# Row factors of an FFN quantisation made column by column with scalars

## The diff under test

Each instruction on a 128x2 tile with a second tensor becomes two instructions on single columns of 128x1, with a constant or a scalar for each row in place of the second tensor. The clamp, the scale and both factors are changed; the maximum and the inverse are not. `fq_v` counts 10 steps a batch where it counted 6, and the waits follow.

```diff
-        fq_v, xr_a, xq_g = sig("fq_v", 6), sig("xr_a", TT), sig("xq_g")
+        fq_v, xr_a, xq_g = sig("fq_v", 10), sig("xr_a", TT), sig("xq_g")
...
 def quantised(f):
-    act.wait_ge(fq_v.sem, fq_v.at(f, 4))
+    act.wait_ge(fq_v.sem, fq_v.at(f, 6))
...
 def gate_tanh(f, i):
-        act.wait_ge(fq_v.sem, fq_v.at(f, 6))
+        act.wait_ge(fq_v.sem, fq_v.at(f, 10))
...
 def row_max_bounded(f):
     dve.wait_ge(fq_v.sem, fq_v.at(f, 1))
-    dve.scalar_tensor_tensor(fs[:, 1, :], fs[:, 0, :], 1e-5, fs[:, 0, :], ALU.max, ALU.max).then_inc(fq_v.sem, 1)
+    for t in range(TT):
+        dve.tensor_scalar(fs[:, 1, t:t + 1], fs[:, 0, t:t + 1], 1e-5, None, ALU.max).then_inc(fq_v.sem, 1)
 def row_inverse(f):
-    dve.wait_ge(fq_v.sem, fq_v.at(f, 2))
+    dve.wait_ge(fq_v.sem, fq_v.at(f, 3))
     dve.reciprocal(fs[:, 2, :], fs[:, 1, :]).then_inc(fq_v.sem, 1)
 def row_scale(f):
-    dve.wait_ge(fq_v.sem, fq_v.at(f, 3))
-    dve.scalar_tensor_tensor(fs[:, 3, :], fs[:, 2, :], -254.0, minus_half[:, 0:TT], ALU.mult, ALU.mult)\
-        .then_inc(fq_v.sem, 1)
+    dve.wait_ge(fq_v.sem, fq_v.at(f, 4))
+    for t in range(TT):
+        dve.tensor_scalar(fs[:, 3, t:t + 1], fs[:, 2, t:t + 1], 127.0, None, ALU.mult).then_inc(fq_v.sem, 1)
 def row_factors(f):
-    dve.wait_ge(fq_v.sem, fq_v.at(f, 2))
+    dve.wait_ge(fq_v.sem, fq_v.at(f, 3))
     wait(dve, th_a, f - 1, 4)
-    dve.scalar_tensor_tensor(fs[:, 5, :], fs[:, 1, :], w_gu[:, 3:4], minus_half[:, 0:TT], ALU.mult, ALU.mult)\
-        .then_inc(fq_v.sem, 1)
-    dve.scalar_tensor_tensor(fs[:, 4, :], fs[:, 1, :], w_gu[:, 1:2], fs[:, 1, :], ALU.mult, ALU.mult)\
-        .then_inc(fq_v.sem, 1)
+    for t in range(TT):
+        dve.tensor_scalar(fs[:, 5, t:t + 1], fs[:, 1, t:t + 1], w_gu[:, 3:4], -0.5, ALU.mult, ALU.mult)\
+            .then_inc(fq_v.sem, 1)
+    for t in range(TT):
+        dve.tensor_scalar(fs[:, 4, t:t + 1], fs[:, 1, t:t + 1], w_gu[:, 1:2], fs[:, 1, t:t + 1], ALU.mult,
+                          ALU.mult).then_inc(fq_v.sem, 1)
...
 def inner_max(f, t):
-    dve.wait_ge(fq_v.sem, fq_v.at(f, 6))
+    dve.wait_ge(fq_v.sem, fq_v.at(f, 10))
```

## The computation

```python
def _act_quant(x):
    scale = 127.0 / jnp.clip(jnp.max(jnp.abs(x), axis=-1, keepdims=True), 1e-05)
    xq = jnp.clip(jnp.round(x * scale), -128.0, 127.0) / scale
    return x + jax.lax.stop_gradient(xq - x)

def _bitlinear(x, w):
    return jnp.einsum('bsi,oi->bso', _act_quant(x), _weight_quant(w))

gate = jax.nn.silu(_bitlinear(x, w_gate))
up = _bitlinear(x, w_up)
return _bitlinear(gate * up, w_down)
```

## Baseline

| | before |
|---|---|
| time, median of 3 runs | 715.84 us (715.34 to 716.31) |
| the profiled execution's own time | 711.05 us |
| its span | 709.3 us |
| TensorE matmul busy | 614.1 us (87%) |
| VectorE busy | 618.5 us (87%) |
| ScalarE busy | 566.2 us (80%) |
| GpSimd busy | 506.6 us (71%) |

### One profiled run, no edit

The page is one execution under the profiler, slowest core; times in us unless marked ns, Lnnn a source line. Parts: engine busy times, 40 slices in busy tenths (PEclk is TensorE's granted clock), DMA queues, the critical chain, the costliest instruction groups (busy, mean ns, idle before and its releaser), DMA issues. The chain is left out here.

```text
span 709.3 us, 16642 instructions
## 1 busy us (share of the span) xinstructions
PE 614.1 (87%) x4892; PEld 451.7 (64%) x4892; DVE 618.5 (87%) x2387; ACT 566.2 (80%) x1189; POOL 506.6 (71%) x781
## 2 busy tenths in 40 slices
PE   5578999999999999999999998999999979784642
PEld 4365676777768686867677675868676757552311
DVE  4466788999999999999999999999999999885853
ACT  3157978999898989888889988998989878966431
POOL 4176696969877887878888888888778865744322
PEclk9989999999999999999999999999999999997865
DMA  6999873465646462736556663846353641221101
GB/s 200 155 227 180 110 135 61 82 113 121 106 88 107 102 118 59 134 55 110 85 93 73 143 98 65 145 76 111 75 120 56 117 79 41 51 61 46 44 16 44
DMA packets 106104, 69.20 MB, mean 98 GB/s; under 512 B 47200, under 2 KB 106016, under 8 KB 106016
## 3 DMA queue, kind: packets, MB, share of 16 engines
q1 hardware_dynamic: 106016, 68.14, 53.0%
HBM read 28.73 MB, written 4.26 MB: 47 GB/s over the span
## 5 line engine op out<-in xcount | busy, mean ns | idle before, releaser
L1854 DVE CUSTOM_DVE_ANT_0 sc<-pS,bias 128x256 f32<-128x256 f32 x512 | 194.7, 416 | 26.9 <-PE pS L291 22.3
L1040 POOL TENSOR_SCALAR sc<-sc,mx 128x256 f32<-128x256 f32 x336 | 167.6, 511 | 12.1 <-DVE mx L1854 11.6
L1317 ACT ACTIVATE pr<-pT 128x512 f32<-128x512 f32 x256 | 147.5, 602 | 11.9 <-PE pT L309 10.9
L309 PE MATMUL pT<-ident,sc 128*128 128x128 f32 x1024 | 148.6, 275 | 7.0 <-ACT pr L1317 3.7
L309 PEld LDWEIGHTS pT<-ident,sc 128*128 128x128 f32 x1024 | 119.1, 142 | 26.2 <-issue 10.4
L291 PE MATMUL pS<-ks,qs 96*128 96x256 bf16 x512 | 93.1, 278 | 22.5 <-DVE mx L1854 16.6
L1305 ACT ACTIVATE sc<-sc,mx 128x256 f32<-128x256 f32 x176 | 84.1, 514 | 6.9 <-DVE mx L1854 6.9
L291 PEld LDWEIGHTS pS<-ks,qs 96*128 96x128 bf16 x512 | 44.5, 99 | 53.6 <-DVE mx L1854 31.9
L326 PE MATMUL pO<-pr,va 128*32 128x256 f32 x1024 | 68.5, 385 | 0.5 <-ACT oT L1327 0.5
L1007 POOL TENSOR_TENSOR rs<-ve,minus_half 128x2 f32<-128x2 f32 x48 | 34.3, 715 | 44.0 <-DVE ve L1885 43.7
L1062 POOL TENSOR_SCALAR hq<-h 128x512 bf16<-128x512 f32 x64 | 38.6, 621 | 30.7 <-ACT h L1516 28.7
(11 more groups left out here) (291 smaller groups left out, 1680.8 us busy)
## 6 DMA issues: line engine op xcount, KB each, us to landing
qs<-parts SPq DMA_DIRECT2D x96, 128.0 KB, 4.6
ks<-parts SPq DMA_DIRECT2D x96, 128.0 KB, 5.2
mb<-mrows SPq DMA_DIRECT2D x16, 512.0 KB, 3.9
xin<-in_x SPq DMA_DIRECT2D x16, 256.0 KB, 4.6
xb<-in_x SPq DMA_DIRECT2D x16, 256.0 KB, 3.4
cx<-in_ctx SPq DMA_DIRECT2D x32, 128.0 KB, 2.1
out<-hq SPq DMA_DIRECT2D x16, 256.0 KB, 2.3
bias<-in_L_attn_pos_bias SPq DMA_DIRECT2D x4, 768.0 KB, 8.0
```

What stands on the lines that cost most here:

```text
L309: ins = pe.transpose(bank[:, kt * S + t * P:kt * S + t * P + P], sc[:, s % RING, t, kt * P:kt * P + P], ident[:])
L1040: ins = pool.tensor_scalar(sc[:, s % RING, t, :], sc[:, s % RING, t, :], -1.0, mx[:, s % RING, t:t + 1], ALU.mult, ALU.add)
L1317: act.activation(flat(pr[:, s % RING, :, :]), pT[s % 2][:, :], ACT.Exp, scale=-1.0)\
L1854: dve.tensor_tensor_reduce(out=sc[:, s % RING, t, :], in0=pS[s % 2][:, t * S:t * S + S], in1=bias[:, s, t * P:t * P + S][:, ::-1], scale=1 ...
```

## Expected

VectorE, busy for 87% of the span, was taken to bound the kernel, with TensorE as busy in the middle. About half of a 4.5 to 8 us VectorE saving kept gave 712.4 us, range 707.5 to 717.0 us.

## On the chip

Run time went down by 0.71%.

| | before | changed |
|---|---|---|
| time, median of 8 runs each | 715.59 us (713.3 to 718.16) | 710.42 us (707.76 to 713.15) |
| ratio, 95% interval | | 0.9929 (0.9902 to 0.9956) |
| profiled execution, its span | 711.05 us, 709.3 us | 711.37 us, 709.6 us |
| VectorE busy | 618.5 us | 614.4 us |

A forecast was written before the change was run, and what follows sets the result against it.

The forecast's parts named there:

- the clamp waits for GpSimd: At the row maxima's clamp on VectorE: it averages 766 ns against 147 ns, one lasting 1.97 us until GpSimd's TENSOR_TENSOR ended.
- The saving on VectorE: Four instructions costing 26.7 us over 16 batches become columns taking perhaps 19 us; it saves 4.5 to 8 us.
- the share of it that is kept: Over the whole kernel, about half of VectorE's saving shortens the time, because TensorE is as busy.
- the price of the factors: The 64 columns reading a scalar from memory were put at about 200 ns each, an estimate, 12.8 us together.
- the rule for the wait: A VectorE instruction with two tensors waits for GpSimd's two-tensor instruction; single columns with scalars show no such stretch, mean 147 ns.
- time taken out of VectorE pulls in the scores: VectorE's fixed order carries score work and row factors, so time removed can pull in later scores, though TensorE limits how much.
- The last batch: At the kernel's last batch nothing contends, and the added columns lengthen the chain by some tenths of a us.
- The strongest way to the other side: Waits only move to VectorE's next two-tensor instruction; 64 more instructions add 9.4 us, half on the path: 720.5 us; slower 0.18.

## Review

### Why the prediction was right, and where its steps missed

The forecast was 712.4 us with a range from 707.5 to 717.0, and the change measured 710.42 us: faster, as forecast, and by 5.2 us where 3.4 were expected. The step that the clamp waits for GpSimd came out. The saving on VectorE, the share of it that is kept, the price of the factors and half of the rule for the wait missed.

**The main cause.** The clamp of the row maxima, an instruction 128x2 wide with a second tensor, was held on VectorE while GpSimd was in instructions of its own: 12.3 us in 16 clamps, up to 1.97 us for one, where single columns with a constant take 3.4 us and none over 155 ns. The scale next to it would have taken the wait up. With the clamp alone changed, the kernel came to 0.9962 of before, and the scale rose from 3.4 to 8.6 us. With clamp and scale changed, it came to 0.9917, as much as the whole change run beside it (0.9920). With all but the clamp changed, it stayed at 0.9995. The clamp alone ran on another chip than clamp and scale, and their intervals just meet (0.9946 to 0.9977 and 0.9884 to 0.9949); what parts them is the time of twelve batches of equal work, which fell by 2.8 us with the clamp alone and by 4.4 us with both. Over twelve batches of the middle, in which VectorE is busy 97% of the time, the same work took 419.2 us before and 414.3 us after, and VectorE's busy time in it fell from 406.78 to 402.31 us.

**What bounds the kernel.** The step that time taken out of VectorE pulls in the scores held. The step that only about half of the saving would be kept, because TensorE is as busy, missed: within the middle stretch 4.9 us came back for 4.47 us of VectorE. TensorE was busy there for 401.75 of 419.2 us, less than VectorE's 406.78, and it stayed at 401.51 us when the stretch became shorter.

**The saving on VectorE.** Between 4.5 and 8 us were expected of the four steps themselves. Their busy times add up to 26.7 us before and 19.1 us after (3.4 + 3.4 + 5.2 + 7.1), so 7.6 us less; that neighbouring columns overlap, two of 146 ns taking 0.21 us together, is counted in them. But the running maximum of the memory attention (`mm<-am`), which comes behind them, rose from 14.1 to 20.2 us, and the forecast's sum left that out. Two instructions further on fell, one from 8.3 to 7.0 us (`am<-mm,cs`) and one from 5.1 to 4.1 us (`nrm<-cv`). Together these give 3.8 us less, and over the whole span VectorE's busy time fell by 4.1 us. So the saving was put too high and the share of it that is kept too low. That these two errors partly cancelled was luck.

**Why the clamp waits.** The step said that an instruction of VectorE with two tensors waits for GpSimd's two-tensor instruction. That was half of it. In the trace of before, 13 of the 16 clamps ran beside GpSimd instructions. They took 206 to 1966 ns, and each ended 2 to 21 ns after one of those instructions did; the three clamps with none beside them took 161 or 162 ns. A clamp 128x2 wide with a constant and no second tensor was held as long, 829 ns in the mean and 1.95 us at the longest, and brought no gain (ratio 1.0012, 0.9999 to 1.0025). Single columns with a second tensor were held too, up to 1.94 us, and made the kernel slower (1.0031). Of the four forms of the clamp only the single column without a second tensor passed freely: in the changed kernel 26 of the 32 ran beside GpSimd instructions, and none took over 155 ns. Two columns alone do not make an instruction wait either: the reciprocal, 128x2 with one tensor, took at most 167 ns there, and one of 0.17 us lay wholly within GpSimd's `xb`.

The Trainium skill, "SBUF — State Buffer", section "Who interferes with whom", names two kinds of VectorE instruction, one with two SBUF inputs and one in a 2-port mode, as those that contend with GpSimd for a port pair held for a whole instruction. By that rule the traces agree on which clamps waited; they go beyond it on how long, as six of the 13 outlasted the GpSimd instruction that they met first and ended with a later one. The Trainium skill, "Advanced Engine Details and Errata", section "2x-2p Requirements", wants the most major non-unit dimension even in source and destination, or odd, over 1 and equal in both, for a 2-port mode; that a tensor of 128x2 waited and one of 128x1 did not agrees with it, though no run here shows the mode itself.

Nor need GpSimd's instruction have two tensors: in the trace of before, one clamp lasted from 424.30 to 426.25 us; GpSimd's two-tensor instruction beside it (`xb`) ended at 425.32, and one-tensor instructions followed there (`sc`, one of which ended at 426.24). No run here changed GpSimd's own instructions; that they are what holds the clamp is read from these times.

**The factors.** Their columns were put at about 200 ns, an estimate given without a row. Those with one scalar from memory took 203 ns, but those with two took 263 ns, so the 64 add up to 14.9 us where 12.8 were expected; overlapped, they kept VectorE busy for 12.3 us where the two instructions had taken 11.0. With clamp and scale alone changed, the two instructions that became cheaper further on took 12.4 us together, where they took 11.1 us with the factors changed too, so that the 1.3 us seem to come back there. The whole kernel ran at 0.9917 of before without the factors' columns and at 0.9920 with them: neither use nor loss that these runs could measure.

**The last batch.** The step that nothing contends there and that the added columns lengthen its chain by some tenths of a us came out: before's clamp took 161 ns there, and from the start of the row maximum to the end of the last factor VectorE took 1.55 us before and 1.99 us in the changed kernel.

**The strongest way to the other side.** It said that the waits would only move to the next two-tensor instruction, and that the kernel would end at 720.5 us. The move was real: of the 8.9 us that the clamp lost, 6.1 us came back at the running maximum. Yet the kernel gained. In one batch of the middle the clamp of before started 0.24 us after GpSimd's two-tensor instruction `xb`; in the changed kernel it is the running maximum that meets the same `xb`, 0.83 us after its start, so 0.59 us less of it is left to wait for, and by then the scale for ScalarE is made. ScalarE's total wait for the scale fell from 11.0 us to 6.3 us. How much of the gain that earlier scale brings by itself was not isolated.

**Open.** Single columns with a second tensor measured 2.2 us above before, by their ratio, but their profiled execution, at 713.87 us the fastest of twelve, needed 419.2 us for the twelve batches, as before did. Where the rest of that loss lies isn't shown.

### What to carry to other kernels

Where one engine can hold up another, a tiny instruction can cost as much as a large one: look for groups whose mean lies far above that of others of their size, here 766 ns against 147 ns, and read in the timeline what the other engine did when the long ones ended. Removing the wait at one instruction can hand it to the next that can be held, as from the clamp to the scale and on to the running maximum here; so convert more than the first, measure where the wait then lands, and look at the groups behind the change before counting the gain. Judge such a change over a stretch of equal work in the steady middle: the two whole spans here, 709.3 and 709.6 us, hid a gain of 4.9 us.

### What the runs showed of the hardware

A TENSOR_SCALAR with one tensor of 128x2 was held beside GpSimd (16 clamps from 168 to 1954 ns), while one of 128x1 with a constant never was (32 clamps from 114 to 155 ns), nor was a RECIPROCAL of 128x2 (16 from 127 to 167 ns in the changed kernel). A held instruction is not always released at the end of the GpSimd instruction that it met first: before the change, one clamp lasted from 307.55 to 309.52 us, through GpSimd's `am` and then `xb`, which ended at 309.49. In the changed kernel a single-column TENSOR_SCALAR took 146 ns in the mean with constants, 203 ns with one scalar read from memory and 263 ns with two.
